# A recommendation tower on one core: the end of each tile's second layer moved into the next tile, a different split of the looked-up fields, and a new order of the first two tiles

## Chip, core and metric

The kernel runs on one core of a Trainium2 chip. The core has five engines that run their own instruction streams and meet at semaphores: TensorE (PE, matrix products; PEld is its weight load), VectorE (DVE), ScalarE (ACT), GpSimd (POOL) and SyncE (SP, which here only issues DMAs). The metric is the device time of one execution in microseconds (us), the median of several runs; less is better.

## What is computed

For each of 1024 samples, 26 rows of 32 numbers are looked up, one in each table, and two layers of field interactions are formed and summed over the 32 numbers. Three dense layers follow.

```python
e  = stack([tbl_f[ids[:, f]] for f in range(26)], axis=1)       # (1024, 26, 32)
x1 = einsum('bik,bjk,hij->bhk', e, e, W1) + b1[None, :, None]   # 128 outputs
x2 = einsum('bik,bjk,hij->bhk', x1, e, W2) + b2[None, :, None]  # 128 outputs
z  = sum(concatenate([x1, x2], axis=1), axis=-1)                # (1024, 256)
h  = maximum(concatenate([z, dense_ctx], axis=1) @ W_top1 + b_top1, 0)
h  = maximum(h @ W_top2 + b_top2, 0)
y  = h @ W_top3                                                 # (1024, 1)
```

## The kernel before

The batch is cut into 8 tiles of 128 samples. The sum over the 32 numbers makes everything linear in the sums over k of products of two and three fields. So the two weight tensors are folded once, at the start (`s1`, `u_mem`, the adds of line 588, then transposes on PE into `wr_mem`), and each tile forms the products of three fields summed over k (`sums`) and multiplies them by the folded weights.

One tile goes through the engines like this.

- POOL gathers the rows of the tables, one indirect DMA for each field (line 400): 26 for tiles 0 and 1, 18 for tiles 2 to 7. The other 8 fields of the later tiles, those with small tables (the hot fields), are looked up at the start by compares and matrix products: `make_one_hot(i)` on DVE (line 475, 8 compares for each field, in two halves) turns the ids of all six later tiles into ones and zeros, `hot(n)` on PE (line 820) multiplies them by the table, and `keep_hot(n)` on ACT keeps the result in `hot_feats`.
- DVE transposes the gathered rows (lines 486 and 488, in four groups of fields) and forms products of two fields, `pairs[1]` (`rows_of_m`) and `pairs[0]` (`rows_of_s` and the rows of b). Tiles 0 and 1 do this piecewise (`early_s`, `early_m`, `early_l`, `early_r`) between the compares and the adds of the folding, tiles 2 to 7 in `late_tile`. ACT copies the features into `blocks` (line 942), the moving operand.
- PE multiplies pairs by blocks (line 750): 13 fills of PSUM banks, 5 from `pairs[1]` and then 8 from `pairs[0]`. ACT drains every fill into `sums` (line 960).
- Five groups of moves inside SBUF, DMAs that SP issues in `move_sums`, rearrange `sums` so that the contraction uses more of the 128 rows: `pack`, the cross rows, and `host`, which puts rows of the first 5 fills into unused rows of 12 units of the last 8 fills.
- PE multiplies `sums` by the folded weights, 31 units, in three parts: `z2_packed` and `z2_first` (19 units), and `z2_last` (line 758 too, 12 units, after all `host` moves). `z1` is 3 more products.
- The dense layers of the tile before stand between: `hidden1` (lines 787 and 788) after the first 5 fills of the next tile, with the add and the rectifier on DVE (line 584) and ACT (line 973), and `hidden2` (line 797) after `z2_first`.

The order on each engine is the order in which the code is written; there is no scheduler. A tile on PE is: 5 fills, `hidden1` of the tile before, 8 fills, `z2_packed`, `z2_first`, `hidden2` of the tile before, `z2_last`, `z1`. On SP the ids of tile t+2 (`load_ids`) stand before the moves of tile t.

```python
HOT0 = 2                                              # hot fields serve tiles 2 to 7
HOST_RECT = (BB_RECT, ONE_S, HOSTED)                  # rows 79 to 115
HOST_SPARE = (ROWS[0], P, HOSTED + BH * BH)           # rows 123 to 128
HOST_ONES = (ONE_S, ROWS[0], ROWS[1] - SS)            # rows 115 to 123, after the cross rows were read
```

Of the kernel before, what the change touches and what calls it, by code (L numbers as in the profile page):

```python
# [11 lines left out]
P = 128  # L12
# [14 lines left out]
HOT0 = 2  # L27
# [3 lines left out]
HOT_GROUPS = ((0, 1), (2, 3), (4, 5), (6,), (7,))  # L31
# [3 lines left out]
assert sorted(ORDER) == list(range(FIELDS)) and [i for g in HOT_GROUPS for i in g] == list(HOT)  # L35

# [77 lines left out]
P2_FILLS = sum(c for c, _, _ in FILLS)  # L114

# [22 lines left out]
def dlrm_tower(nc, ids, hot_ids, table_row, tables, dense_t, w1, w2_t, vectors, wt1, wt2, out):  # L138
    with ExitStack() as ctx:
# [43 lines left out]
        def parts_in(flat):  # L183
            return [flat[:, h * PART_W:(h + 1) * PART_W].rearrange("p (c n) -> p c n", c=PART_CHUNKS)
                    for h in range(HOT_PARTS)]
# [5 lines left out]
        one_hot = (own_parts, sum_parts, weight_parts, own_parts, own_parts, u_parts, own_parts, u_parts)  # L191
# [32 lines left out]
        def hot_ps(n, i):  # L224
            at = HOT_GROUPS[n].index(i) * HOT_N
            return banks[:, HOT_BANKS[n], at:at + HOT_N]
# [50 lines left out]
        PACK_DMAS, HOST_DMAS = 2, 3  # L277
# [11 lines left out]
        def _(sp):  # L289
            def load_hot_ids(i):  # L290
                if i >= HOT_SLOTS:
                    sp.wait_ge(hot_ready, (i + 1 - HOT_SLOTS) * HOT_PARTS)
                sp.dma_start(hot_idx[:, i % HOT_SLOTS, :], hot_ids[i:i + 1, :].broadcast_to([P, HOT_W])).then_inc(
                    hot_ids_loaded[i], 16)
# [46 lines left out]
            def move_sums(g, t):  # L341
                sp.wait_ge(bank_drained, fill(g, t, P2_FILLS))
                pack(sums, packed_moved)
                sp.dma_start(sums[MB:CROSS_ROWS[1], CROSS_UNIT + 1, :],
# [7 lines left out]
                host(sums, hosted_moved, *HOST_SPARE)  # L352
# [34 lines left out]
        def _(pool):  # L387
# [6 lines left out]
            def gather(g, t, late=False):  # L394
                pool.wait_ge(ids_loaded[t % 2], (g + (t // 2 + 1)) * 16)
                pool.sem_inc(gather_started, 1)
                for n in LATE if late else range(len(GROUPS)):
                    done = (late_gathered if late else gathered)[t % 2][n]
                    for f in GROUPS[n]:
# [7 lines left out]
            gather(0, HOT0, late=True)  # L407
# [6 lines left out]
        def _(dve):  # L414
# [44 lines left out]
            def make_one_hot(i, parts=range(HOT_PARTS)):  # L459
# [3 lines left out]
                if one_hot[i] is weight_parts:  # L463
# [613 lines left out]
```

## Time and profile before

| | |
|---|---|
| median of 3 runs | 266.39 us (264.44 to 266.42) |
| profiled execution | 265.89 us, of which the span of the profile 264.1 us |
| PE busy | 238.8 us, 90% of the span |
| POOL busy | 161.9 us, 61% |
| DVE busy | 154.3 us, 58% |
| ACT busy | 126.0 us, 48% |
| granted clock of TensorE | full in all 40 slices of the span |

The span is what the engines' records cover; 1.8 us of the execution lie around it. Busy shares are averages over a start of some 88 us, in which the weights are folded and the hot fields are looked up, and six tiles that follow at an even pace.

### The profile page before, as it was taken

Reading aid. Unit: us, or ns where it says so; the run is one execution under the profiler, and the core shown is the slowest. Engines: PE = TensorE matmul, PEld = TensorE weight load, DVE = VectorE, ACT = ScalarE, POOL = GpSimd, SP = SyncE. Lnnn points to the kernel's source line nnn. Section 1 sums busy time; section 2 is a strip of 40 time slices with the busy share of each in tenths; the row PEclk is TensorE's granted clock in tenths of the full one; section 3 lists DMA queues with packets and bytes.
Section 4 is the critical chain, followed back from the end, with each engine's and each line's share of the span. In section 5 each row is a group of like instructions: output and inputs, shape, how many; then the busy total and the mean of one; then the engine's idle time right before and its main releaser. Section 6 shows DMA issues by size and latency. Waiting matters only on the chain.

```text
span 264.1 us, 6222 instructions
## 1 busy us (share of the span) xinstructions
PE 238.8 (90%) x2491; PEld 218.8 (83%) x2491; DVE 154.3 (58%) x422; ACT 126.0 (48%) x240; POOL 161.9 (61%) x167
## 2 busy tenths in 40 slices
PE   0999896798986899899989989998999899899996
PEld 0466393797875889899979989998999899899994
DVE  7699999999958957605911960592097039401001
ACT  0577722658150627444814763482456247345222
POOL 6777777788777777777777777777777710000000
PEclk9999999999999999999999999999999999999999
DMA  5951100611458120302211230212022010201100
GB/s 153 300 164 52 33 19 12 157 47 29 122 116 259 14 56 17 71 15 53 57 33 26 46 74 12 55 27 64 13 56 68 13 43 6 54 0 43 49 10 1
DMA packets 14786, 16.12 MB, mean 61 GB/s; under 512 B 4910, under 2 KB 12626, under 8 KB 14763
## 3 DMA queue, kind: packets, MB, share of 16 engines
q1 hardware_dynamic: 9643, 13.17, 17.9%
q0 software_dynamic: 5120, 2.63, 5.9%
q8 instruction: 16, 0.26, 0.4%
q14 instruction: 7, 0.06, 0.1%
HBM read 10.10 MB, written 0.00 MB: 38 GB/s over the span
## 4 chain that ended last, share of the span: by engine, by line
PE 55%; DMA 19%; DVE 12%; SPq 4%; ACT 4%; POOL 3%; issue 2%; POOLq 0%
PE banks L750 34%; DMA sums<-sums 14%; PE banks L758 9%; DVE one_hot L475 4%; POOL rows L400 3%; PE banks L787 2%; PE banks L788 2%; DVE u_mem L588 2%; DMA rows<-in_tbl,idx 2%; SPq L347 2%; DVE wr_mem L475 2%; DMA hot_idx<-in_hot_ids 2%; PE banks L820 2%; ACT sums L960 1%; ACT wr_mem L1008 1%
## 5 line engine op out<-in xcount | busy, mean ns | idle before, releaser
L400 POOL DMA_INDIRECT rows<-in_tbl,idx x160 | 160.3, 1002 | 49.5 <-issue 47.8
L750 PE MATMUL banks<-blocks,pairs 128*123 128x108 f32 (+1 forms) x1024 | 92.1, 250 | 2.9 <-ACT blocks L942 2.0
L750 PEld LDWEIGHTS banks<-blocks,pairs 128*123 128x123 f32 (+1 forms) x1024 | 91.1, 168 | 3.9 <-ACT blocks L942 2.4
L960 ACT ACTIVATE sums<-banks 123x432 f32<-123x432 f32 (+2 forms) x104 | 55.6, 538 | 43.5 <-PE banks L750 38.8
L758 PE MATMUL banks<-sums,wr_mem 115*128 115x128 f32 (+3 forms) x496 | 59.3, 277 | 7.7 <-DMA sums<-sums 6.9
L758 PEld LDWEIGHTS banks<-sums,wr_mem 115*128 115x128 f32 (+3 forms) x496 | 56.7, 192 | 9.7 <-DMA sums<-sums 8.4
L584 DVE TENSOR_TENSOR h_sb<-banks,h_dense 128x512 f32<-128x512 f32 x7 | 4.8, 692 | 70.0 <-PE banks L788 70.0
L942 ACT ACTIVATE blocks<-feats 32x832 f32<-32x832 f32 (+2 forms) x40 | 31.0, 774 | 15.0 <-DVE banks L488 14.6
L505 DVE TENSOR_TENSOR pairs<-banks,feats 128x512 f32<-128x512 f32 (+3 forms) x32 | 33.8, 1056 | 0.0
L499 DVE TENSOR_TENSOR pairs<-banks,feats 128x128 f32<-128x128 f32 (+8 forms) x116 | 30.6, 331 | 0.1
L475 DVE TENSOR_SCALAR one_hot<-hot_idx,row_sb 125x768 f32<-125x768 int32 x32 | 19.0, 663 | 6.2 <-DMA hot_idx<-in_hot_ids 6.2
L736 PE MATMUL banks<-s,wr_mem 128*128 128x358 f32 x52 | 17.0, 489 | 0.0
L820 PE MATMUL banks<-one_hot,hot_tables 125*32 125x192 f32 x256 | 11.6, 328 | 5.4 <-DVE one_hot L475 4.6
L736 PEld LDWEIGHTS banks<-s,wr_mem 128*128 128x128 f32 x52 | 10.6, 203 | 7.2 <-issue 1.5
L588 DVE TENSOR_TENSOR u_mem<-u_mem 128x24 f32<-128x24 f32 (+19 forms) x89 | 16.0, 255 | 0.0
L486 DVE STREAM_TRANSPOSE feats<-rows 128x192 f32<-128x192 f32 (+1 forms) x26 | 14.1, 542 | 3.2 <-DMA rows<-in_tbl,idx 3.2
L820 PEld LDWEIGHTS banks<-one_hot,hot_tables 125*32 125x32 f32 x256 | 8.3, 110 | 8.8 <-DVE one_hot L475 4.1
L719 PE MATMUL banks<-dense_sb,wt_d 128*128 128x512 f32 x16 | 9.1, 720 | 6.1 <-DMA dense_sb<-in_dense_t 6.1
L968 ACT ACTIVATE z_sb<-banks 128x128 f32<-128x128 f32 x7 | 1.9, 277 | 25.8 <-PE banks L779 25.8
L935 ACT ACTIVATE u_mem<-banks 128x358 f32<-128x358 f32 x26 | 12.2, 469 | 4.1 <-PE banks L736 0.9
L797 PE MATMUL banks<-h_sb,wt_sb 128*128 128x128 f32 x112 | 13.7, 275 | 0.0
L797 PEld LDWEIGHTS banks<-h_sb,wt_sb 128*128 128x128 f32 x112 | 13.1, 192 | 0.0
(68 smaller groups left out, 184.8 us busy)
## 6 DMA issues: line engine op xcount, KB each, us to landing
hot_idx<-in_hot_ids SPq DMA_DIRECT2D x8, 384.0 KB, 5.3
rows<-in_tbl,idx POOLq DMA_INDIRECT x160, 2.3
sums<-sums SPq DMA_DIRECT2D x8, 216.0 KB
hot_tables<-in_tbl SPq DMA_DIRECT2D x8, 125.0 KB
sums<-sums SPq DMA_DIRECT2D x8, 120.0 KB
wr_mem<-in_w_t SPq DMA_DIRECT2D x1, 896.0 KB, 9.0
wr_mem<-in_w_t SPq DMA_DIRECT2D x1, 768.0 KB, 5.7
sums<-sums SPq DMA_DIRECT2D x8, 90.0 KB
```

What stands on the lines that cost most here:

```text
L400: pool.indirect_dma_start(rows[t % 2][:, f * K:(f + 1) * K], None, tables[f], bass.IndirectOffsetOnAxis(ap=idx[t % 2][:, f:f + 1], axis=0) ...
L475: last = dve.tensor_scalar(one_hot[i][h][0:size, c, :], hot_idx[0:size, i % HOT_SLOTS, :], row_sb[0:size, k:k + 1], None, ALU.is_equal)
L499: last = dve.tensor_tensor(places[:, :, :, at:at + n - d], upper[:, :, :, 0:n - d], lower[:, :, :, d:n], ALU.mult)
L505: return dve.tensor_tensor(to[:, :, row:row + na * nb].rearrange("p r (a b) -> p r a b", b=nb), feats_ps[:, b:b + nb, :].rearrange("p (o b ...
L588: return dve.tensor_tensor(to, to, part, ALU.add)
L736: pe.matmul(banks[:, U_RING[n % len(U_RING)], 0:US], w2_sb[:, j, :], s1[:, 0:US], start=True, stop=True).then_inc(u_made, 1)
L750: last = pe.matmul(banks[0:ROWS[c], RING[k % 3], (r - r0) * width:(r - r0 + 1) * width], pairs[c][:, r, :], blocks[:, r, :, COL0[c]:COL0[c ...
L758: last = pe.matmul(z_ps[:, 1, :], wr[0:n, unit, :], sums[0:n, unit, :], start=(start and unit == units[0]), stop=(unit == Z2_LAST[-1]))
L797: last = pe.matmul(h2_ps[:, m, :], wt2_sb[:, c, m * P:(m + 1) * P], h1_sb[:, c, :], start=(c == 0), stop=(c == TOP1 // P - 1))
L820: last = pe.matmul(hot_ps(n, i)[q * K:(q + 1) * K, :], hot_tables[0:size, i, k, :], one_hot[i][h][0:size, c, q * HOT_N:(q + 1) * HOT_N], s ...
L942: last = act.activation(blocks[part, :, q, 1 + lo:1 + hi], feats[part, :, lo:hi], ACT.Copy)
L960: act.activation(sums[0:ROWS[c], UNIT0[c]:UNIT0[c] + COLS[c], r0 * Q:(r0 + n) * Q].rearrange("w c (r q) -> w c r q", q=Q), banks[0:ROWS[c] ...
```

## The change

There are four edits.

1. **The last units move.** `z2_last` and `z1` of tile t-1 no longer end that tile on PE: they stand behind the first 5 fills of tile t. `hidden1` moves from behind the 5 fills to behind the fourth of the 8 (`H1_AT`). On ACT `keep_z` and `keep_h1` follow, the first drain of a tile waits for the moves of the tile before, and the one pass of copies into `blocks` becomes two. On SP the cross rows of a tile wait for `z1` of the tile before. The last tile goes through the same function.
2. **Moves merged.** The three `host` moves of a tile become two (36 rows, and 13 rows after the cross rows were read), those of the weights one.
3. **Four hot fields serve five tiles.** Fields 4 to 7 are looked up by compares for tiles 3 to 7 only, 640 columns and not 768; tile 2 gathers these four fields, so POOL issues 22 gathers for it. The groups of hot fields on PE are (0, 1), (2), (3), (4, 5), (6, 7).
4. **The first two tiles reordered on DVE.** The compares of field 3 move behind the folding, the last transposes of tile 0 before most of the folding, and the compares of fields 6 and 7 behind all of tile 1.

```diff
-HOT0 = 2
+HOT_FROM = (2, 2, 2, 2, 3, 3, 3, 3)
+HOT0 = min(HOT_FROM)
+HOT_EARLY = HOT_FROM.count(HOT0)
-HOT_GROUPS = ((0, 1), (2, 3), (4, 5), (6,), (7,))
+HOT_GROUPS = ((0, 1), (2,), (3,), (4, 5), (6, 7))
...
+HOST = (BB_RECT, P, HOSTED)
 HOST_RECT = (BB_RECT, ONE_S, HOSTED)
-HOST_SPARE = (ROWS[0], P, HOSTED + BH * BH)
-HOST_ONES = (ONE_S, ROWS[0], ROWS[1] - SS)
+HOST_ONES = (ONE_S, P, HOSTED + BH * BH)
...
+H1_AT, H1_KEPT_AT = P2_FILLS + 3, P2_FILLS + 5
...
-            def move_sums(g, t):
+            def move_sums(g, t, before=True):
                 sp.wait_ge(bank_drained, fill(g, t, P2_FILLS))
                 pack(sums, packed_moved)
+
+                if before:
+                    sp.wait_ge(z_made, g * 2 + t)
...
                 host(sums, hosted_moved, *HOST_RECT)
-                host(sums, hosted_moved, *HOST_SPARE)
...
             load_ids(0, 0)
+            load_hot_tables(2)
             load_hot_ids(4)
-            load_hot_tables(2)
             load_hot_tables(3)
-            load_hot_ids(5)
             sp.wait_ge(turn_kept, PACKED_TURNS)
             pack(wr, weights_moved)
-            host(wr, weights_moved, *HOST_RECT)
-            host(wr, weights_moved, *HOST_SPARE)
-            host(wr, weights_moved, *HOST_ONES)
-            move_sums(0, 0)
+            host(wr, weights_moved, *HOST)
+            load_hot_ids(5)
+            move_sums(0, 0, before=False)
...
-            gather(0, HOT0, late=True)
+            gather(0, HOT0, late=True, first=range(HOT_EARLY, SS))
...
             early_l(0)
-            make_one_hot(3)
             dve.wait_ge(folds, 2)
             two_of_b(M0, MS, 1)
-            early_r(0)
             two_of_m_by_b(1)
             within_m(1)
+            early_r(0)
...
+            turn_s(1)
+            make_one_hot(3)
+            early_s(1)
             make_one_hot(4)
-            early_s(1)
-            make_one_hot(5)
             early_m(1)
             early_l(1)
+            make_one_hot(5)
+            early_r(1)
             make_one_hot(6)
-            early_r(1)
             make_one_hot(7)
             add_dense(0, 0)
             dve.wait_ge(hot_kept, len(HOT_GROUPS))
-            late_tile(0, HOT0)
+            late_tile(0, HOT0, first=True)
...
             def tile(g, t, first=False):
-                for k in range(len(FILLS)):
+
+                for k in range(P2_FILLS):
                     sums_fill(g, t, k)
-                    if k == P2_FILLS - 1:
+                if not first:
+                    z2_last(g, t - 1)
+                    z1(g, t - 1, z_ps[:, 0, :]).then_inc(z_made, 1)
+                for k in range(P2_FILLS, len(FILLS)):
+                    sums_fill(g, t, k)
+                    if k == H1_AT:
...
                 hidden2(g, t - 1, first)
-                z2_last(g, t)
-                z1(g, t, z_ps[:, 0, :]).then_inc(z_made, 1)
...
             def drains(g, t, first=False):
+
+                act.wait_ge(hosted_moved, (g * 2 + t) * (16 * HOST_DMAS))
+                act.wait_ge(cross_m_moved, (g * 2 + t) * 16)
                 for k in range(len(FILLS)):
                     drain(g, t, k)
-                    if first and k == P2_FILLS - 1:
+                    if k == P2_FILLS - 1 and not first:
+                        keep_z(g, t - 1)
+                    if k == H1_AT and first:
+                        keep_h1(g, t - 1)
                         keep_hot(len(HOT_GROUPS) - 1)
-                    if k == len(FILLS) - 4:
+                    if k == H1_KEPT_AT and not first:
                         keep_h1(g, t - 1)
 
-            def tile(g, t):
-                keep_z(g, t - 1)
-                drains(g, t)
-                columns(g, t + 1, 3, 0, FIELDS).then_inc(blocks_made, 1)
+            def tile(g, t, first=False):
+                drains(g, t, first)
+                first_columns(g, t + 1)
+                last_columns(g, t + 1)
                 keep_h2(g, t - 1)
```

How this stands on the engines is shown at two places. The first is PE from the end of tile 1 into tile 2. Line 750 (780 after the change) are the fills, 758 (788) the units of z2, 777 and 779 (807 and 809) `z1`, 787 and 788 (817 and 818) `hidden1`, 797 (827) `hidden2`. Before:

```order
34 L758 MATMUL banks<-sums,wr_mem 128x128 x19
35 L797 MATMUL banks<-h_sb,wt_sb 128x128 x8
36 L758 MATMUL banks<-sums,wr_mem 128x128 x12
37 L777 MATMUL banks<-sums,wr_mem 128x128
38 L779 MATMUL banks<-sums,wr_mem 128x128 x2
39 L750 MATMUL banks<-blocks,pairs 75x72 x32
40 L787 MATMUL banks<-z_sb,wt_z 128x128
```

The same place after the change:

```order
35 L788 MATMUL banks<-sums,wr_mem 128x128 x19
36 L827 MATMUL banks<-h_sb,wt_sb 128x128 x8
37 L780 MATMUL banks<-blocks,pairs 75x72 x32
38 L788 MATMUL banks<-sums,wr_mem 128x128 x12
39 L807 MATMUL banks<-sums,wr_mem 128x128
40 L809 MATMUL banks<-sums,wr_mem 128x128 x2
41 L780 MATMUL banks<-blocks,pairs 123x108 x16
42 L817 MATMUL banks<-z_sb,wt_z 128x128
```

The 12 units and `z1` went behind the 32 products of the first 5 fills, and half of the 8 fills went ahead of `hidden1`.

The second place is DVE at the last groups of tile 1: line 475 (493) are compares, 486 and 488 (507 and 509) the transposes, 499 and 505 (520 and 526) the pair products. Before:

```order
166 L475 TENSOR_SCALAR one_hot<-hot_idx,row_sb 125x768 x8
167 L486 STREAM_TRANSPOSE feats<-rows 128x6x32
168 L488 STREAM_TRANSPOSE banks<-rows 128x192
169 L499 TENSOR_TENSOR pairs<-banks,feats 128x32x6
170 L499 TENSOR_TENSOR pairs<-banks,feats 128x32x5
171 L499 TENSOR_TENSOR pairs<-banks,feats 128x32x4
172 L499 TENSOR_TENSOR pairs<-banks,feats 128x32x3
173 L499 TENSOR_TENSOR pairs<-banks,feats 128x32x2
174 L499 TENSOR_TENSOR pairs<-banks,feats 128x32
175 L505 TENSOR_TENSOR pairs<-banks,feats 128x32x36
176 L475 TENSOR_SCALAR u_mem<-hot_idx,row_sb 125x768 x8
177 L584 TENSOR_TENSOR h_sb<-banks,h_dense 128x512
```

After the change:

```order
165 L493 TENSOR_SCALAR one_hot<-hot_idx,row_sb 125x640 x8
166 L507 STREAM_TRANSPOSE feats<-rows 128x6x32
167 L509 STREAM_TRANSPOSE banks<-rows 128x192
168 L520 TENSOR_TENSOR pairs<-banks,feats 128x32x6
169 L520 TENSOR_TENSOR pairs<-banks,feats 128x32x5
170 L520 TENSOR_TENSOR pairs<-banks,feats 128x32x4
171 L520 TENSOR_TENSOR pairs<-banks,feats 128x32x3
172 L520 TENSOR_TENSOR pairs<-banks,feats 128x32x2
173 L520 TENSOR_TENSOR pairs<-banks,feats 128x32
174 L526 TENSOR_TENSOR pairs<-banks,feats 128x32x36
175 L493 TENSOR_SCALAR u_mem<-hot_idx,row_sb 125x640 x8
176 L493 TENSOR_SCALAR one_hot<-hot_idx,row_sb 125x640 x8
```

The compares ahead of the last transposes of tile 1 were those of field 6 and are now those of field 5, and the compares of fields 6 and 7 stand in a row behind them.

## Rows read from the trace of the kernel before

**Rows 1.** The page, busy us, share of the span, number of instructions: PE.

```profile
PE 238.8 (90%) x2491; PEld 218.8 (83%) x2491; DVE 154.3 (58%) x422; ACT 126.0 (48%) x240; POOL 161.9 (61%) x167
```

**Rows 2.** Waits of PE from 110 us on: total us, times, longest.

```profile
PE banks L758 <- DMA sums<-sums: 5.9, 6, 1.2
```

**Rows 3.** The chain that ended last, from 205 us: start us, us, what.

```profile
205.63 2.94 PE banks L758 x24
...
209.24 4.32 PE banks L750 x64
...
215.39 6.88 PE banks L750 x64
...
222.85 0.76 SPq L347
...
223.65 2.69 DMA sums<-sums
...
228.99 2.94 PE banks L758 x24
...
232.60 4.32 PE banks L750 x64
...
245.62 4.26 PE banks L758 x38
249.88 1.79 PE banks L797 x16
...
252.34 2.95 PE banks L758 x24
255.29 0.22 PE banks L898 x2
```

**Rows 4.** Timeline of ACT, tile 1: start, us, the copies into blocks, idle before.

```profile
75.83 3.06 ACT L942 ACTIVATE blocks<-feats 32x640 f32<-32x640 f32 x4
...
85.90 1.56 ACT L942 ACTIVATE blocks<-feats 32x192 f32<-32x192 f32 x4 [4.02 <-DVE banks L488]
```

**Rows 5.** Timeline of DVE, 39 to 105 us.

```profile
39.27 4.86 DVE L475 TENSOR_SCALAR one_hot<-hot_idx,row_sb 125x768 f32<-125x768 int32 x8
...
48.48 9.84 DVE L588 TENSOR_TENSOR u_mem<-u_mem 128x48 f32<-128x48 f32 x44
...
58.24 4.31 DVE L475 TENSOR_SCALAR one_hot<-hot_idx,row_sb 125x768 f32<-125x768 int32 x8
...
80.15 4.99 DVE L475 TENSOR_SCALAR one_hot<-hot_idx,row_sb 125x768 f32<-125x768 int32 x8 [3.67 <-DMA hot_idx<-in_hot_ids]
85.06 0.54 DVE L486 STREAM_TRANSPOSE feats<-rows 128x192 f32<-128x192 f32 x1
...
101.06 0.54 DVE L486 STREAM_TRANSPOSE feats<-rows 128x192 f32<-128x192 f32 x1 [1.85 <-DMA rows<-in_tbl,idx]
...
104.65 0.41 DVE L491 COPY pairs<-banks 128x256 f32<-128x256 f32 x1
```

**Rows 6.** Timeline of PE, 47 to 110 us.

```profile
47.70 11.45 PE L750 MATMUL banks<-blocks,pairs 128*75 128x72 f32 x128 [2.01 <-ACT blocks L942]
...
77.56 2.94 PE L758 MATMUL banks<-sums,wr_mem 128*128 128x128 f32 x24 [1.00 <-DMA sums<-sums]
...
87.56 4.51 PE L750 MATMUL banks<-blocks,pairs 128*75 128x72 f32 x64 [0.86 <-issue]
...
107.79 1.95 PE L797 MATMUL banks<-h_sb,wt_sb 128*128 128x128 f32 x16
```

**Rows 7.** Timeline of POOL, start, us: one gather of tile 1, three of tile 2.

```profile
57.16 6.21 POOL L400 DMA_INDIRECT rows<-in_tbl,idx  x1 [0.30 <-issue]
...
77.57 0.94 POOL L400 DMA_INDIRECT rows<-in_tbl,idx  x1 [0.31 <-issue]
...
81.31 0.95 POOL L400 DMA_INDIRECT rows<-in_tbl,idx  x1 [0.30 <-issue]
...
98.79 0.94 POOL L400 DMA_INDIRECT rows<-in_tbl,idx  x1 [0.30 <-issue]
```

More of the change, by code:

```diff
@@ L35, with hot_n @@
 assert sorted(ORDER) == list(range(FIELDS)) and [i for g in HOT_GROUPS for i in g] == list(HOT)
+def hot_n(i):
+    return (TILES - HOT_FROM[i]) * R
+HOT_AT = [Q * sum(hot_n(j) for j in range(i)) for i in HOT]
 def triangle(n):
@@ L392, in _, with gather @@
                                base=0, pattern=[[-1, P]], channel_multiplier=1).then_inc(ident_made, 1)
-            def gather(g, t, late=False):
+            def gather(g, t, late=False, first=()):
                 pool.wait_ge(ids_loaded[t % 2], (g + (t // 2 + 1)) * 16)
                 pool.sem_inc(gather_started, 1)
-                for n in LATE if late else range(len(GROUPS)):
+                for n, fields in enumerate(GROUPS):
                     done = (late_gathered if late else gathered)[t % 2][n]
-                    for f in GROUPS[n]:
+                    for f in fields if n or not late else first:
                         pool.indirect_dma_start(
@@ L462, in make_one_hot @@
                     dve.wait_ge(row_loaded, 16)
[L463 removed]
+                if hot_parts[i] is weight_parts:
                     dve.wait_ge(u_kept, FIELDS)
[L466 removed]
+                if hot_parts[i] is u_parts:
                     dve.wait_ge(turn_made, TURNS)
[L468 removed]
+                before = [j for j in range(i) if hot_parts[j] is hot_parts[i]]
                 size = tables[i].shape[0] // HOT_CHUNKS
@@ L479, in transpose @@
             def transpose(g, t, n, late=False):
-                if late:
+                fs = slice(GROUPS[n].start, GROUPS[n].stop)
+                if late and n == 0:
+                    fs = slice(HOT_EARLY, SS)
+                    dve.wait_ge(late_gathered[t % 2][n], 16 * (SS - HOT_EARLY))
+                elif late:
                     dve.wait_ge(late_gathered[t % 2][n], (g + t // 2) * (16 * len(GROUPS[n])))
@@ L564, in early_r, with late_tile @@
                 last_rows_of_b()
-            def late_tile(g, t):
+            def late_tile(g, t, first=False):
                 feats_free(g, t)
-                hot = hot_feats[:, :, bass.ds(g * (2 * R) + (t - HOT0) * R, R)]
-                dve.tensor_copy(feats[:, :, 0:SS].rearrange("p r f -> p f r"), hot)
-                dve.tensor_copy(feats_ps[:, 0:SS, :], hot).then_inc(feats_made[0], 1)
+                n = HOT_EARLY if first else SS
+                hot = hot_feats[:, 0:n, bass.ds(g * (2 * R) + (t - HOT0) * R, R)]
+                dve.tensor_copy(feats[:, :, 0:n].rearrange("p r f -> p f r"), hot)
+                last = dve.tensor_copy(feats_ps[:, 0:n, :], hot)
+                if first:
+                    transpose(g, t, 0, late=True)
+                else:
+                    last.then_inc(feats_made[0], 1)
                 for n in LATE:
@@ L883, in _ @@
                     tile(g, t)
+            tile(*LAST)
             g, t = LAST
-            for k in range(len(FILLS)):
-                sums_fill(g, t, k)
-                if k == P2_FILLS - 1:
-                    hidden1(g, t - 1)
-            z2_packed(g, t)
-            z2_first(g, t)
-            hidden2(g, t - 1)
             z1(g, t, banks[:, Z1_BANK, 0:P]).then_inc(last_z1_made, 1)
@@ L1018, in _ @@
             keep_hot(3)
-            drains(0, 1, first=True)
-            columns(0, 2, 3, 0, FIELDS).then_inc(blocks_made, 1)
-            keep_h2(0, 0)
+            tile(0, 1, first=True)
             tile(0, 2)
```

42 lines of the change are left out of this document (23 added, 19 removed).

## The prediction

> **What bounds the kernel now.** I read the page first: PE is busy for 90% of the span [rows 1]. So a gain must come out of PE's idle time, out of work taken from it, or out of an earlier start. Then the waits of PE. From 110 us on there is one kind, six waits of 5.9 us together, of `z2_last` for the moves inside `sums` [rows 2]. Then the chain of work that ended last, to see what those waits hang on. In a tile it runs from PE's last fill over one drain, SP's issue of the cross rows at 222.85, their landing, the last `host` move and its landing to `z2_last` at 228.99 [rows 3]. PE has only 19 units and `hidden2` to put into that stretch: 215.39 + 6.88 = 222.27 to 228.99 is 6.72 us, and 4.26 + 1.79 = 6.05 us of work stand in it. The tile before lasted from 209.24 to 232.60, 23.36 us. At the start, the first fills begin at 47.70, behind a wait for the copies into `blocks`, and those of tile 1 at 87.56 [rows 6]. Last I looked at POOL, which nobody waits for long: the transposes of tile 2's last group waited 1.85 us for gathers [rows 5]. This is the one to watch when PE comes earlier.
>
> **Edit 1, the last units.** A tile on PE is then 4.32 (5 fills) + 3.61 (`z2_last` and `z1`, 228.99 to 232.60) + 6.88 (8 fills) + 1.83 (`hidden1`, 213.56 to 215.39) + 4.26 + 1.79 = 22.69 us [rows 3]. No work is added; only the wait goes. The moves land 6.72 us behind the last fill, thus 16.64 + 6.72 = 23.4 us into the tile, and PE wants them 4.3 us into the next one, at 27.0: 3.6 us of cover. What is late next? Four steps within one tile, counted from its first fill. (a) ACT's copies for the next tile are two passes now, 3.06 + 1.56 = 4.62 us [rows 4]. Behind a last drain at about 17.2 they end at 21.8; PE wants them at 22.69, which leaves 0.9 us. (b) DVE's `late_tile` stands behind the add of `hidden1`, now 13.2 us into the tile. Its transposes and first products took 3.59 us (101.06 to 104.65 [rows 5]), with the copies and two earlier transposes about 6.2; `pairs[1]` is there at 19.5, 3 us early. (c) ACT's first drain waits for the moves, 23.4, when the first fill is full at 23.6: nothing, and two free banks behind it. (d) SP holds the cross move behind `z1`, 7.9 us into the tile, and everything queued on SP behind it waits for drains at 17.2 anyway. So I cost the move at nothing and take the wait off: five periods, from tile 2 to tile 7, at 22.69 us.
>
> The last tile gets 3.61 us of `z2_last` and `z1` of tile 6. From its first fill to the end of the span it takes 22.69 + 0.67 (`z1`, 251.67 to 252.34) + 2.95 + 8.8 (255.29 to 264.1) = 35.1 us, and the moves land at 23.4, just when `z1` is done [rows 3].
>
> **Edits 2 and 4, the start.** The compares of field 3 (4.86 us) leave the place ahead of tile 0's last transposes and seven adds come in, at 9.84 / 44 = 0.22 us each [rows 5]: 3.3 us earlier, so tile 0's fills start at 44.4. Drains, transposes of the weights and the moves follow by the same 3.3 us; the folding on DVE ends 4.86 earlier, at 53.4, and is not late. SP issues two weight moves and one of `sums` fewer, at some 0.76 us each, and one load of ids more ahead of `sums`; I count 1 us. So `z2_last` of tile 0, at 77.56 [rows 6], starts at 73.3 to 74.3, `z1` ends at about 77.5, and the products of fields 4 and 5 take under 3 us: tile 1 can start at 80 to 81. On DVE its last transposes, 85.06, lose the 3.67 us wait for the ids of field 6 [rows 5] and come 4.9 us earlier with the folding, while three sets of compares stay ahead of them: 76.5, copies done by 79. I take 81.0 for tile 1, against 87.56. From there to the end of `hidden2` were 107.79 + 1.95 - 87.56 = 22.2 us [rows 6] with the same parts in it. PE is ready for tile 2 at 103.2.
>
> **Edit 3, four gathers more.** The shorter compares and products come to some 2 us on DVE and 1 on PE, inside the sum above. The gathers are the price. Tile 2's 18 went from 77.57 to 98.79 [rows 7], (98.79 - 77.57) / 17 = 1.248 us apart. With 22, the last starts 21 x 1.248 = 26.2 us behind the first. From that start to the end of the first products of tile 2 were 104.65 - 98.79 = 5.86 us [rows 5, 7]. When does the first start? POOL never waits for anybody before it, but one gather of tile 1 took 6.21 us and not 0.94 [rows 7], while DVE ran compares from 58.24 on, directly behind adds [rows 5]. It ended at 63.37, after the eight compares.
>
> So the row shows a gather that stood through eight compares. The Trainium skill (SBUF — State Buffer, "Who interferes with whom") says that GpSimd and a VectorE instruction in a two-port mode share a port pair as an exclusive lock, and whoever comes second is blocked for the whole instruction. By that rule alone a gather waits for one compare, 4.31 / 8 = 0.54 us, and the first gather of tile 2 comes at about 73, whatever the order; here it waited for all eight, so rule and row differ.
>
> The bounds are therefore no such stall, 77.57 - 5.27 = 72.3, and the same stall, 77.57. The compares of field 6, from 80.15, ran beside a gather of 0.95 us at 81.31 [rows 5, 7], and the new order has transposes, not adds, ahead of every set but the early one of field 2. I take 72.3. Then the last gather of tile 2 starts at 98.5, `pairs[1]` is there at 104.4, and PE, ready at 103.2, waits 1.2 us. Afterwards POOL needs 18 x 1.248 = 22.5 us for a tile and PE 22.7, so POOL keeps just ahead.
>
> **Sum.** 104.4 + 5 x 22.69 + 35.1 = 253.0 us of span. Outside it lie 265.89 - 264.1 = 1.8 us: 254.8, and with a few tenths for gathers that land unevenly **255.0 us**. The profiled run stands 0.5 us under the median of 266.39, which is within the three runs' spread, so I take it for the median too.
>
> **Rivals.**
> - *The stall of the gather stays* (field 3's compares catch one): first gather at 77.57, `pairs[1]` of tile 2 at 109.7, everything after by 5.3 later: 260.3 us. For it: it is in the trace. Against it: one set in eight.
> - *The gathers do not bind*, because they land sooner or the slow gathers beside the adds get fewer: tile 2 at 103.2, 253.8 us.
> - *The change does not do what it says*: the wait for moves only turns into one for `blocks` (0.9 us of room in (a)). Each microsecond beyond it counts five times; with PE's old period of 23.6, 255.0 + 5 x 0.95 = 259.8 us.
> - *Slower*: gathers stand still through all compares that run beside them. The five sets behind the folding are some 8 x 0.54 x (1 + 4 x 640 / 768) = 18.7 us, the last two without a break. Then the first gather of tile 2, or those within it, are late by up to 18.7: 273.7 us. It decides from 11 us of standstill on (266 us). Against it: the gather of 0.95 us at 81.31, beside the compares of field 6 [rows 5, 7].
>
> **How the numbers follow.** The forecast has 0.53, the stall 0.22, gathers not binding 0.07, the turned wait 0.08, slower 0.05, anything else 0.05. The forecast's own spread is about 1.5 us. The range runs from 252.5, under the case in which gathers do not bind, to 261.5, over the stall and the turned wait; beyond it are the standstill and rest, about 0.13. One per cent, 2.7 us, is about what a measurement of this kernel can tell from no change. Faster by more than that, below 263.7: 0.89; the standstill at its lower prices and the rest give 0.06 for within, 0.05 for slower.
>
> **What the next profile would show.** PE's row of waits for `sums` from 110 us on should be gone, a tile last 22.7 us, the first fills start near 44.4 and those of tile 1 near 81. If I am right about POOL, PE waits about a microsecond for `pairs` at tile 2 and the first gather of tile 2 starts near 72; a 6 us gather beside compares would show the stall. A PE wait for `blocks` at every tile would show the turned wait. The prediction is wrong if tile 2 starts far from 104, or if the even tiles do not lie 22.7 us apart.

## The result and the profile after

The changed kernel takes 257.65 us (median of 4 runs, 257.21 to 260.25) against 266.4 (264.44 to 267.38): a ratio of 0.971, 95% interval 0.966 to 0.976. The forecast was 255.0, range 252.5 to 261.5. The profiled run took 258.01 us, span 256.2. Runs more than 1.5% above the fastest of their kernel are left out of all ratios, so a ratio can lie off the quotient of two medians.

The page's busy line, which answers to [rows 1], and all waits of PE from 100 us on, which answer to [rows 2]:

```profile
PE 236.5 (92%) x2491; PEld 220.1 (86%) x2491; DVE 151.0 (59%) x424; ACT 131.4 (51%) x264; POOL 164.3 (64%) x171
```

```profile
PE banks L780 <- DVE pairs L526: 2.1, 1, 2.1
```

The six waits for moves are gone from this list; it has a single wait, of another kind, for the pairs ahead of tile 2. The chain of the last tile, against [rows 3] (start us, us, what):

```profile
221.24 4.32 PE banks L780 x64
225.55 2.73 PE banks L788 x24
...
239.00 2.67 DMA sums<-sums
...
241.69 2.74 DMA sums<-sums
...
244.47 2.94 PE banks L788 x24
```

`z2_last` of tile 6 (225.55) runs straight behind the 5 fills of tile 7; in the last tile the chain still runs through the moves, but PE stands idle for them for only some 0.1 us. PE's timeline, against [rows 6]: tile 0, `z2_last` of tile 0, the hot products ahead of tile 1, tile 1, the hot products inside it, `hidden2` of tile 0, tiles 2 and 3 (in brackets, the idle time before, and what ended it).

```profile
43.65 11.45 PE L780 MATMUL banks<-blocks,pairs 128*75 128x72 f32 x128 [3.10 <-ACT blocks L970]
...
73.21 4.57 PE L788 MATMUL banks<-sums,wr_mem 128*128 128x128 f32 x24 [2.81 <-DMA sums<-sums]
...
78.37 2.38 PE L850 MATMUL banks<-u_mem,hot_tables 125*32 125x160 f32 x64
80.57 2.36 PE L850 MATMUL banks<-one_hot,hot_tables 125*32 125x160 f32 x64
82.86 8.01 PE L780 MATMUL banks<-blocks,pairs 128*75 128x72 f32 x96
...
92.60 2.38 PE L850 MATMUL banks<-u_mem,hot_tables 125*32 125x160 f32 x64
94.80 2.36 PE L850 MATMUL banks<-one_hot,hot_tables 125*32 125x160 f32 x64
...
104.87 1.95 PE L827 MATMUL banks<-h_sb,wt_sb 128*128 128x128 f32 x16
108.89 4.51 PE L780 MATMUL banks<-blocks,pairs 128*75 128x72 f32 x64 [2.07 <-DVE pairs L526]
...
131.33 4.48 PE L780 MATMUL banks<-blocks,pairs 128*75 128x72 f32 x64
```

A tile lasts 131.33 - 108.89 = 22.44 us. Two things stand out: `z2_last` of tile 0 took 4.57 us where [rows 6] have 2.94, and tile 2 waits 2.07 us for its pairs. Stretches of 1 us around that `z2_last` (window: length, busy us and instructions of PE, PEld, DVE, ACT, POOL, then the granted clock, DMA share, GB/s):

```profile
73.00:74.00 1.00, 0.79 (x3) 0.80 (x4) 1.00 (x4) 0.99 (x2) 0.69 (x2) 0.61 0.28 74
74.00:75.00 1.00, 1.00 (x7) 1.00 (x6) 1.00 (x3) 0.02 (x1) 1.00 (x1) 0.50 0.55 103
75.00:76.00 1.00, 1.00 (x7) 1.00 (x6) 0.90 (x2) 0.00 (x0) 0.70 (x2) 0.50 0.69 198
76.00:77.00 1.00, 1.00 (x8) 1.00 (x8) 0.00 (x0) 0.00 (x0) 0.70 (x2) 0.69 1.06 334
77.00:78.00 1.00, 1.00 (x11) 1.00 (x11) 0.00 (x0) 0.00 (x0) 0.70 (x2) 1.00 1.05 270
```

The granted clock is at 0.50 (1.2 GHz) for some 3 us behind a wait of 2.81 us. The wait at tile 2 is read on DVE and POOL, against [rows 5] and [rows 7]. On DVE: the adds, then the last transposes of tile 1 and of tile 2, both behind gathers. On POOL: a slow gather beside the adds, tile 2's first gather and its last.

```profile
44.43 9.00 DVE L616 TENSOR_TENSOR u_mem<-u_mem 128x96 f32<-128x96 f32 x37
...
80.22 0.58 DVE L507 STREAM_TRANSPOSE feats<-rows 128x192 f32<-128x192 f32 x1 [4.32 <-DMA rows<-in_tbl,idx]
...
105.07 0.55 DVE L507 STREAM_TRANSPOSE feats<-rows 128x192 f32<-128x192 f32 x1 [5.01 <-DMA rows<-in_tbl,idx]
```

```profile
44.78 2.36 POOL L418 DMA_INDIRECT rows<-in_tbl,idx  x1 [0.31 <-issue]
...
75.37 0.94 POOL L418 DMA_INDIRECT rows<-in_tbl,idx  x1 [0.30 <-issue]
...
102.39 0.94 POOL L418 DMA_INDIRECT rows<-in_tbl,idx  x1 [0.30 <-issue]
```

ACT's copies, against [rows 4], end at 82.67 for tile 1, 0.19 us before PE begins it, and at 130.54 for tile 3, 0.8 us before PE begins that one:

```profile
81.10 1.57 ACT L970 ACTIVATE blocks<-feats 32x192 f32<-32x192 f32 x4 [1.96 <-DVE banks L509]
...
125.92 4.62 ACT L970 ACTIVATE blocks<-feats 32x640 f32<-32x640 f32 x8
```

**Where the time came from**, by the two spans (264.1 and 256.2, 7.9 us): the last tile starts at 221.24 instead of 232.60 [rows 3], 11.4 us earlier, and takes 34.96 instead of 31.5 us, since it has `z2_last` and `z1` of tile 6 in it. How much of the 11.4 is the start? In the kernel before, `hidden2` of tile 0 ended at 109.74 [rows 6], and `z2_last` and `z1` of tile 1 followed; now tile 2 begins at 108.89. So the start as a whole gives 0.85 us, and seven of the 7.9 us come behind it. Which edit gives what was then tried.

### The profile page after: what moved, and what is told of

It is laid out like the page before. It is cut to its first block, busy times and chain, and to the rows that moved or that the text cites. A ratio compares the mean times of both kernels' runs of the same rounds, so it can differ in the third digit from the quotient of the medians.

```text
span 256.2 us, 6245 instructions
## 1 busy us (share of the span) xinstructions
PE 236.5 (92%) x2491; PEld 220.1 (86%) x2491; DVE 151.0 (59%) x424; ACT 131.4 (51%) x264; POOL 164.3 (64%) x171
## 4 chain that ended last, share of the span: by engine, by line
PE 54%; POOL 30%; issue 9%; DMA 4%; DVE 1%; ACT 0%; SPq 0%; POOLq 0%
POOL rows L418 30%; PE banks L780 26%; PE banks L788 16%; PE banks L827 3%; PE banks L817 2%; DMA sums<-sums 2%; PE banks L818 2%; PE banks L809 1%; DMA rows<-in_tbl,idx 1%; DVE pairs L526 1%; PE banks L938 1%; DMA idx<-in_ids 1%; PE banks L833 1%; PE banks L807 1%; PE banks L930 0%
## 5 line engine op out<-in xcount | busy, mean ns | idle before, releaser
L418 POOL DMA_INDIRECT rows<-in_tbl,idx x164 | 162.7, 992 | 50.7 <-issue 49.7
L780 PE MATMUL banks<-blocks,pairs 128*123 128x108 f32 (+1 forms) x1024 | 93.2, 250 | 5.2 <-ACT blocks L970 3.1
L788 PE MATMUL banks<-sums,wr_mem 115*128 115x128 f32 (+3 forms) x496 | 60.5, 281 | 4.2 <-DMA sums<-sums 3.2
L788 PEld LDWEIGHTS banks<-sums,wr_mem 115*128 115x128 f32 (+3 forms) x496 | 58.3, 196 | 5.1 <-DMA sums<-sums 3.3
L970 ACT ACTIVATE blocks<-feats 32x640 f32<-32x640 f32 (+1 forms) x64 | 36.3, 568 | 12.7 <-DVE banks L509 12.1
L507 DVE STREAM_TRANSPOSE feats<-rows 128x192 f32<-128x192 f32 (+2 forms) x27 | 14.6, 542 | 21.9 <-DMA rows<-in_tbl,idx 21.9
L493 DVE TENSOR_SCALAR one_hot<-hot_idx,row_sb 125x768 f32<-125x768 int32 (+1 forms) x32 | 17.4, 614 | 3.0 <-DMA hot_idx<-in_hot_ids 3.0
L749 PEld LDWEIGHTS banks<-dense_sb,wt_d 128*128 128x128 f32 x16 | 3.5, 223 | 9.8 <-DMA dense_sb<-in_dense_t 6.2
L509 DVE STREAM_TRANSPOSE banks<-rows 128x192 f32<-128x192 f32 (+2 forms) x27 | 11.7, 432 | 0.0
```

The lines of the kernel that those rows point to most:

```text
L418: pool.indirect_dma_start(rows[t % 2][:, f * K:(f + 1) * K], None, tables[f], bass.IndirectOffsetOnAxis(ap=idx[t % 2][:, f:f + 1], axis=0) ...
L493: last = dve.tensor_scalar(one_hot(i, h, c), hot_idx[0:size, i % HOT_SLOTS, 0:Q * hot_n(i)], row_sb[0:size, k:k + 1], None, ALU.is_equal)
L507: dve.transpose(feats[:, :, fs].rearrange("p r f -> p f r"), rows[t % 2][:, fk].rearrange("p (f k) -> p f k", k=K))
L780: last = pe.matmul(banks[0:ROWS[c], RING[k % 3], (r - r0) * width:(r - r0 + 1) * width], pairs[c][:, r, :], blocks[:, r, :, COL0[c]:COL0[c ...
L788: last = pe.matmul(z_ps[:, 1, :], wr[0:n, unit, :], sums[0:n, unit, :], start=(start and unit == units[0]), stop=(unit == Z2_LAST[-1]))
L970: last = act.activation(blocks[part, :, q, 1 + lo:1 + hi], feats[part, :, lo:hi], ACT.Copy)
```

## The experiments

Three theories stood after the first look. **E**: edit 1 brings the gain. **G**: in the changed kernel the gathers set when tile 2 begins, so what edits 2 and 4 win ahead of it is lost there. **C**: an earlier start makes PE's idle stretches longer, and the granted clock falls behind them. The rival to E was that the start brings as much as edit 1, as the prediction's sum has it.

**1. Edit 1 alone, and the rest alone** (before in that session: 265.38).

```diff
-HOT_FROM = (2, 2, 2, 2, 3, 3, 3, 3)        # edit1_alone: edits 2 to 4 undone
+HOT_FROM = (2, 2, 2, 2, 2, 2, 2, 2)
+                host(sums, hosted_moved, *HOST_SPARE)
...
-                if not first:              # no_edit1: the tile as before
-                    z2_last(g, t - 1)
...
+                z2_last(g, t)              # and SP, ACT and the last tile with it
```

> Edit 1 on the kernel before, with the old moves, the old split of the hot fields and the old order of the first two tiles. Theory G (tile 2 starts when its last gathers have become products, so most of the earlier start of edits 2 to 4 is lost there): PE leaves hidden2 of tile 0 at about 110 as before, the products of tile 2 have been there since 105, no wait; then five periods of 22.4 and a tail of 35: span 257.2, time 259.0 us, within 1.5 us of the changed kernel. Rival (the earlier start counts in full, 3 us or more): 261 us or more.

Measured: 257.26 us (256.71 to 257.58), ratio 0.970 [0.966, 0.974].

> Edits 2 to 4 without edit 1: z2_last and z1 end their own tile again, behind the wait for the moves. Theory G: the wait of about 1 us is back in every tile, period 23.6, tile 2 starts at about 110.7 instead of 114.4 in the kernel before; span 260.4, time 262.2 us. Then the two parts alone give 4 and 7 us and together 8.75, not 11. Rival (the parts add up, no overlap): 266.4 - (8.75 - 7.4) = 265 us.

Measured: 268.36 us (266.82 to 270.55), ratio 1.014 [1.008, 1.021]. So edit 1 is the whole gain, and edits 2 to 4 add nothing to it; without it they are a loss of about 1.4%, which neither side had expected. One part lies in the moves. The cross move and the move behind it, which now carries 13 rows, are shown below for one tile; in the same tile of the kernel before they took 2.87 and 2.76 us. Over six tiles, from 104 us on, the cross moves come to 17.1 us here and 17.0 before, the moves behind them to 17.6 and 16.3. PE's waits for them grow by as much, from 4.8 to 6.1 us, five times each from 112 us on. The size alone does not make a move slow (in the last tile it took 2.73).

```profile
176.46 2.82 DMA sums<-sums
...
179.30 3.34 DMA sums<-sums
```

The other part is that the start wins hardly anything here. Tile 1 began at 85.43, 0.1 us behind its copies into `blocks` (85.33) and 2.1 us earlier than before; some 1.75 us of that went to the hot products inside tile 1, which are of two fields now, and tile 2 began at 113.87, against 114.21. The granted clock differs too: it is 0.999 to 1.0 in the runs of edit1_alone and 0.975 to 0.987 in those of no_edit1, where the fills of tile 0 and `z2_last` of tile 0, both behind a wait, each took 1.6 us longer than in the kernel before:

```profile
44.41 13.04 PE L778 MATMUL banks<-blocks,pairs 128*75 128x72 f32 x128 [4.13 <-ACT blocks L970]
...
75.20 4.58 PE L786 MATMUL banks<-sums,wr_mem 128*128 128x128 f32 x24 [2.92 <-DMA sums<-sums]
```

The standing gather of [rows 7] is there with edit 1 alone, beside the compares of field 4 behind the adds (POOL, then DVE of edit1_alone):

```profile
56.62 6.23 POOL L421 DMA_INDIRECT rows<-in_tbl,idx  x1 [0.30 <-issue]
```

```profile
57.70 4.33 DVE L496 TENSOR_SCALAR one_hot<-hot_idx,row_sb 125x768 f32<-125x768 int32 x8
```

**2. Do the gathers set tile 2?** None of them extra, seven instead of four, the adds beside them left out, and the compares back behind the adds.

```diff
-HOT_FROM = (2, 2, 2, 2, 3, 3, 3, 3)
+HOT_FROM = (2, 2, 2, 2, 2, 2, 2, 2)        # no_extra_gathers
+HOT_FROM = (2, 3, 3, 3, 3, 3, 3, 3)        # seven_extra_gathers
...
-            two_of_b(0, SS, 0)             # adds_left_out: these and the rest up to s_m_b(1)
-            two_of_s(M0, MS, W_P2 + SM, MS, 0)
...
-            turn_s(1)                      # compares_behind_adds
             make_one_hot(3)
+            turn_s(1)
```

> The changed kernel with all eight hot fields serving six tiles (768 columns), so POOL has 18 gathers for tile 2 and not 22. Theory G: the products of tile 2 are there 5 us earlier, at 103.7; PE's own readiness, 106.8 plus 0.8 for wider products, then decides: tile 2 starts at 107.6 instead of 108.9, time 256.5 us, 1 us less than the changed kernel, and the PE wait for pairs at tile 2 is gone. Rival P (PE's readiness decides anyway): 0.8 us slower than the changed kernel, 258.5 us.

Measured: 260.9 us (259.14 to 263.05), ratio 0.985 [0.981, 0.990]. The wait at tile 2 is gone, as G wants, but the whole is slower: clock 0.98, the fills of tile 0 took 13.04 us instead of 11.45 and `z2_last` of tile 0 4.32.

> The changed kernel with seven of eight small fields gathered for tile 2 instead of four (three gathers more on GpSimd's queue before the late ones, compares of three more fields on 640 columns). Theory G (the gathers set when tile 2 can begin): the last gather of tile 2 about 3 x 1.25 = 3.75 us later, tile 2 at about 112.6, total 261 to 262, with a wait of 5 to 6 us before tile 2 for the pairs. Rival (gathers have slack, the PE chain sets tile 2): within 0.7 us of the changed kernel, 257 to 258.5.

Measured: 264.28 us (263.05 to 265.08), ratio 0.996 [0.992, 1.000]. The last gather of tile 2 starts at 106.57, 4.2 us later than with four:

```profile
107.30 1.95 PE L827 MATMUL banks<-h_sb,wt_sb 128*128 128x128 f32 x16
113.08 1.16 PE L780 MATMUL banks<-blocks,pairs 128*75 128x72 f32 x10 [3.83 <-DVE pairs L526]
```

G holds in its size (tile 2 at 113.1, forecast 112.6); the time is 2 us above the forecast, at a clock of 0.966 to 0.980 in the four runs: behind the wait of 3.83 us the first 64 matmuls of tile 2 took 6.11 us and not 4.51.

> The changed kernel without the 35 folding adds that follow the first last_rows_of_b of tile 0 on VectorE (that part of the work is missing, the weights are wrong by it). Theory A (the long two-input adds are what made six gathers take 1.2 to 2.4 us there, and that delay reaches tile 2): no gather over 1.2 us between 44 and 53 us, first gather of tile 2 at 71.8 instead of 75.4, its last landing at about 101.5, no wait for pairs before tile 2, which begins when hidden2 of tile 0 ends; 254 to 256. Rival (those gathers are slow for another reason, for example the transfers of that stretch): gathers of 1.2 to 2.4 us remain, tile 2 at 108 to 109, 257 to 258.

Measured: 258.18 us (257.03 to 259.3), ratio 0.973 [0.966, 0.979]. The gathers did what theory A says: after one of 1.82 us at 43.89, beside two adds that stayed, all up to 62 us run at 0.94 or 0.95, the first of tile 2 is at 71.3, the last at 98.53, and PE goes into tile 2 at 108.03 without a wait.

```profile
43.89 1.82 POOL L418 DMA_INDIRECT rows<-in_tbl,idx  x1 [0.30 <-issue]
46.01 0.94 POOL L418 DMA_INDIRECT rows<-in_tbl,idx  x1 [0.30 <-issue]
```

The time was missed: PE came late itself, with `z2_last` of tile 0 at 5.49 us behind a wait of 2.54.

> The changed kernel with the compares of field 3 directly behind the adds of the folding, the transposes of tile 1 behind them. Theory L (a gather in flight when compares follow adds without a break stands until the last compare): one gather of 5 to 6 us near 54 us, the compares at 0.54 us each, everything of tile 2 later by some 4 us: 261.5 us. Rival (the standing gather of the kernel before hung on its phase, not on the order): no gather over 2.5 us, 257.7 us.

Measured: 266.47 us in the middle of ten runs. Three took 257.51 to 261.26, and the ratio of 0.977 [0.970, 0.984] is theirs alone; seven took 264.55 to 268.84, about as long as the kernel before. The profiled run (258.91) has no gather over 1.98 us from 40 us on, although the compares stand right behind adds. Whether a standing gather makes the long runs of this kernel was not seen.

**3. Does the clock take the rest?** Matmuls without a reader fill PE's two idle stretches.

```diff
             hot(1)
+            for n in range(7):
+                pe.matmul(banks[:, RING[2], 0:256], wt1_d[:, 0:P], dense_sb[:, 0:256], start=True, stop=True)
             for k in range(len(FILLS)):
                 sums_fill(0, 0, k)
...
             z2_packed(0, 0, start=False)
+            for n in range(6):             # the same matmul
             z2_last(0, 0)
```

> The changed kernel plus matmuls whose results nobody reads: seven of 128x256 on TensorE just before its wait for the blocks of tile 0 (3.10 us idle in the changed kernel) and six just before its wait for the moves of tile 0 (2.81 us idle), put there to keep TensorE at work. Theory C (the time after an idle stretch is lost to the granted clock): clock 1.0, the first five fills of tile 0 and z2_last of tile 0 (4.57 us in the changed kernel) back at 2.94 us, tile 1 begins 2 to 3 us before 82.9, and the runs lie within 1 us of each other; tile 2 still begins at 108 to 109 because its gathers end then, so 256.5 to 258, no run above 258.5. Rival (the clock falls for another reason than the idle stretch): z2_last still 4.3 to 4.6 us, clock .98 to .99, 257 to 261 with the same spread as before, or later by what the added matmuls take.

Measured: 258.65 us (257.47 to 261.85), ratio 0.974 [0.971, 0.978], clock 0.986 to 1.0. In the profiled run (259.28) `z2_last` is back at 2.94 us and was not waited for. Still nothing is won, since others are not ready. Tile 1 waits 1.70 us and begins at 82.78, where the changed kernel has 82.86; ACT's last copies for it end at 82.69, 0.1 us before:

```profile
82.78 7.98 PE L780 MATMUL banks<-blocks,pairs 128*75 128x72 f32 x96 [1.70 <-issue]
```

```profile
81.13 1.56 ACT L974 ACTIVATE blocks<-feats 32x192 f32<-32x192 f32 x4 [3.83 <-DVE banks L509]
```

So the fall of the clock at `z2_last` of tile 0 cost the changed kernel's profiled run only some 0.1 us at the start of tile 1: the copies, which stand behind tile 1's gathers, would have held it anyway. Tile 2 waits 1.91 us for its gathers, and now the clock falls there:

```profile
108.00:109.00 1.00, 0.37 (x5) 0.40 (x6) 1.00 (x4) 0.00 (x0) 0.93 (x1) 0.98 0.07 16
109.00:110.00 1.00, 1.00 (x11) 1.00 (x10) 1.00 (x5) 0.00 (x0) 0.77 (x1) 0.50 0.12 16
...
112.00:113.00 1.00, 1.00 (x15) 1.00 (x14) 1.00 (x3) 0.59 (x1) 0.69 (x2) 0.82 0.09 16
```

The first 64 matmuls of tile 2 take 6.11 us there, and 4.51 in the changed kernel.

> The same added matmuls in the version in which all eight hot fields serve six tiles (no extra gathers; it took 260.9 in the middle of its runs, at a clock of 0.98). Theory C with the gathers as the second bound: fills of tile 0 11.45 instead of 13.04 us, z2_last 2.94 instead of 4.32, tile 2 at about 107.2 instead of 110.2 and no gather in its way, so 255.5 to 257 and below after_fed by 1 to 2 us. Rival (the gathers don't bound tile 2 in the changed kernel, the PE chain does): same time as after_fed within 0.5 us. Rival (clock falls anyway): 259 to 261.

Measured: 256.45 us (254.82 to 257.98), ratio 0.967 [0.963, 0.971], clock 0.999 to 1.0 in all runs. With G and C both removed, tile 2 starts at 105.82, 3.1 us before that of the changed kernel:

```profile
42.96 11.45 PE L780 MATMUL banks<-blocks,pairs 128*75 128x72 f32 x128 [0.79 <-ACT blocks L974]
...
72.29 2.94 PE L788 MATMUL banks<-sums,wr_mem 128*128 128x128 f32 x24
...
105.82 4.48 PE L780 MATMUL banks<-blocks,pairs 128*75 128x72 f32 x64
```

Against no_extra_gathers the added matmuls bring the ratio from 0.985 to 0.967 and the fills of tile 0 from 13.04 to 11.45 us. In the rows this accounts for 3.0 of the 4.3 us by which tile 2 begins earlier (1.6 at the fills, 1.4 at `z2_last`); the rest lies between the two, where PE waits for moves. Over all traces: with the added matmuls ahead of them, the fills of tile 0 took 11.45 us in five of five; without them, in the new order of the start, in two of seven, and 13.04 to 14.36 in the other five. That is C, as far as it can be shown by feeding PE. What it is worth against edit 1 alone is not settled: its interval, 0.966 to 0.974, overlaps that of this version, and five of the six runs here took 256.36 to 257.98, longer than the profiled one (254.82).

**4. Work instead of filling.** In bestA the products of field 4 move into the second stretch; in the `_top` versions two loads of 512 KB come earlier on SP. All are without extra gathers.

```diff
+            load_hot_tables(4)             # bestA: also groups (4,), (5,), (6, 7)
...
             z2_packed(0, 0, start=False)
+            hot(3)
             z2_last(0, 0)
             z1(0, 0, z_ps[:, 0, :]).then_inc(z_made, 1)
-            hot(3)
+            hot(4)
...
             load_hot_tables(3)
+            sp.dma_start(wt1_z[:, :, :], ...).then_inc(top_loaded, 16)     # _top: moved up from
+            sp.dma_start(wt2_sb[:, :, :], ...).then_inc(top_loaded, 16)    # behind move_sums(0, 0)
             sp.wait_ge(turn_kept, PACKED_TURNS)
```

> All eight hot fields serve six tiles, the hot products of field 4 stand alone between z2_packed and z2_last of tile 0 (where TensorE waited 2.2 to 2.9 us for moves) instead of with field 5 inside tile 1, and seven added matmuls stand before the fills of tile 0. If both the clock and the wait are what the start loses: no drop of the granted clock, z2_last 2.94 us, tile 1's first fill about 81.5, tile 2 at about 105, total 254 to 255.5, the fastest so far. Rival (the compares of field 4 come too late, so that the products wait for VectorE at that place): a wait of 1 us or more before these products, total 256 to 258.

Measured: 256.65 us in the middle, three runs at 254.36 to 254.47 and three at 258.83 to 259.87; the ratio of 0.959 [0.956, 0.963] is that of the three short ones. The profiled run is one of the long ones; its chain shows what tile 1 waited for:

```profile
73.12 8.98 DMA wt_sb<-in_wt
82.09 1.74 issue
83.83 6.26 PE banks L781 x67
```

But ACT's last copies into `blocks` ended at 83.73, behind the load's landing at 82.09 and 0.1 us before PE began. The copies came last, as in after_fed, and the load alone doesn't explain that wait:

```profile
82.17 1.56 ACT L974 ACTIVATE blocks<-feats 32x192 f32<-32x192 f32 x4 [4.30 <-DVE banks L510]
```

> The version without extra gathers and with the added matmuls (256.45 in the middle of its runs, 254.8 in the profiled one), with the two loads of the top layers' weights (512 KB each) issued on SP's queue ahead of its wait for the turns, at about 44 us instead of 71.6 us, where the DMA engines are busy for less than a tenth. Theory T (in most runs these loads land last before tile 1: in the profiled run of after_fed they held tile 1 up by 1.7 us, in that of bestA_fed by 3.9): all runs within 0.8 us of 254.8, no wait before tile 1. Rival (the spread of 254.8 to 258 has another cause, such as the length of single gathers): the same spread and middle as no_extra_fed. Second rival (the loads collide there with the gathers of tile 1, which then set tile 1): 256 to 258 with a wait for blocks before tile 1.

Measured: 257.61 us (255.13 to 259.33), ratio 0.966 [0.960, 0.972]. Theory T falls as the cause of that kernel's spread: tile 1 follows without a wait, yet tile 0 started at 44.67, behind a gather that took 4.56 us from 29.47 on, and the moves of tile 0 were waited for by 2.1 us. The loads may touch tile 1 in another way: from the start of its last gather to the transposes of that group went 6.6 us in no_extra_fed and 4.6 here. This is one pair of traces and was not tested further. The new place was not as idle as expected: the DMA share there, from 44 to 46 us in no_extra_fed, was 0.91.

> The version with the products of field 4 ahead of z2_last of tile 0 (254.4 in three runs, 259.2 to 259.9 in the other three), with the same two loads at about 44 us. Theory T: the slower group of its runs is the load of the top weights that lands at 82.1 and an idle stretch of 3.9 us with a granted clock below 1 behind it; then all runs lie at 254 to 255 at clock 1.0. Rival (in its profiled run the blocks of tile 1 were ready only at 83.73, so VectorE and the gathers of tile 1 hold it up as much): tile 1 still waits, for blocks, and the two groups of runs remain.

Measured: 253.46 us (253.12 to 257.47; four of seven runs within 253.12 to 253.46), ratio 0.954 [0.949, 0.959], the fastest here. The load is no longer waited for; 0.86 us of waiting ahead of tile 1 remain (its copies end at 82.07, PE begins at 82.17). One run of seven is still at 257.47, so theory T's "all runs" missed, and since the interval overlaps bestA_fed's, no gain of the earlier loads is shown. Against no_extra_fed_top (0.960 to 0.972) the hot products in place of the added matmuls are a gain. The profiled run (256.23) is one of the longer ones too, and has that standing gather of tile 0 (POOL, then DVE):

```profile
29.18 4.56 POOL L419 DMA_INDIRECT rows<-in_tbl,idx  x1 [0.30 <-issue]
```

```profile
29.30 4.31 DVE L494 TENSOR_SCALAR wr_mem<-hot_idx,row_sb 125x768 f32<-125x768 int32 x8
```

> The fastest version so far (bestA_fed_top, 253.46 in the middle of its runs) without the seven added matmuls ahead of the fills of tile 0, so that TensorE is idle there for 4 to 5 us while it waits for the blocks of tile 0; nothing else differs. Theory C (an idle stretch of some 3 us costs granted clock behind it): the five first fills of tile 0 and those behind them take 13 to 14 us instead of 11.45, clock 0.98 to 0.99, the whole 255 to 257 with a wider spread. Rival (the added matmuls do nothing; the gain lies in the order of the products and the loads): 253 to 254 like bestA_fed_top.

Measured: 255.46 us (252.95 to 258.04), ratio 0.958 [0.951, 0.965]. The profiled run shows the fall, 13.04 us of fills behind an idle stretch of 3.34:

```profile
43.24 13.04 PE L781 MATMUL banks<-blocks,pairs 128*75 128x72 f32 x128 [3.34 <-ACT blocks L972]
```

Still that run took only 254.56: it has no standing gather at 29 us, its tile 0 began at 43.24 (44.46 in bestA_fed_top) and tile 1 at 80.94 (82.17). The intervals with and without the added matmuls overlap: in this version the clock's price at tile 0 is seen in the row, but not settled in the total.

## Why the prediction was right, and where it was not

- *Edit 1*: right. The waits are gone, the period is 22.44 us (forecast 22.69: behind no wait `z2_last` and `z1` take 225.55 to 228.95, 3.40 us, not 3.61), ACT's room is 0.8 us (0.9), from tile 7's first fill to the end 256.2 - 221.24 = 34.96 (35.1). edit1_alone shows that this edit alone gives 257.26.
- *Edits 2 and 4*: the first fills came at 43.65 (forecast 44.4). "I take 81.0 for tile 1" failed by 1.9 us, on two paths at once. On PE, 2.94 us for `z2_last` became 4.57, a drop of the granted clock of which it had no term, and the products of fields 4 and 5, put at under 3 us, took 4.5 (78.37 to 82.86): they are two fields, and 2 x 1.51 = 3.0 us was the time of the single field at this place in the kernel before. On the way to the copies, the last transposes came at 80.22 instead of 76.5, behind a wait of 4.32 us for gathers, and the copies ended at 82.67 instead of 79. after_fed takes the drop away and still begins tile 1 at 82.78. "With the same parts in it" failed by 1.8 us: the last hot group is two fields now and stands inside tile 1, so from tile 1's start to the end of `hidden2` are 106.82 - 82.86 = 23.96 us and not 22.2.
- *Edit 3*: the mechanism is right, the gathers set tile 2, and no gather stands through a whole set of compares. The term was mis-sized: tile 2 at 108.89 and not 104.4. The first gather came at 75.37 instead of 72.3 (six gathers beside the adds took 1.17 to 2.36 us; adds_left_out brings it to 71.3), the 21 steps took 27.0 instead of 26.2, and from the last gather to PE went 6.5 instead of 5.86 us: 3.1 + 0.8 + 0.6 = 4.5.
- *The sum*: 4.5 late at tile 2, 113.45 - 112.35 = 1.1 early in five periods, 0.1 in the last tile: 3.2 to 3.3 us, which is the profiled run's 258.01 against 254.8.
- *What the sum hid*: it let the start bring much of the gain. edit1_alone, with PE entering tile 2 at 107.83 and no wait, ends as early as the changed kernel. The sum has the start bring 109.74 - 104.4 = 5.3 us; the profile has 0.85. What edits 2 and 4 win on PE, 108.0 to 106.8 at the end of `hidden2`, edit 3's gathers take back. By the prediction's own sign ("if tile 2 starts far from 104") this part failed; the other sign, tiles 22.7 us apart, held.

None of the rivals came as described: the standing gather was not in this trace, PE does not wait for `blocks` from tile 3 on, and the gathers did bind. But 257.65 lies as far from the forecast of 255.0 as from the first rival's 260.3: the gathers brought tile 2's first gather 3.1 us late, where a standing one would have brought 5.3. That the time lies in the range rests in part on luck: the range was made wide for the stall and the turned wait, and another delay filled it.

The Trainium skill (SBUF — State Buffer, "Who interferes with whom") says that, of GpSimd and a VectorE instruction in a two-port mode, the one that comes second is blocked for the whole of the other's instruction; for a gather that would be one compare. Most rows agree (1.10 or 1.11 us beside compares of 0.5, from 84.1 to 90.9 us of the changed kernel); the gathers of 6.23 and 4.56 us stood through eight compares, and the measurement decides. Six sets of eight compares on 768 columns took 4.31 to 4.33 us, all beside a standing gather ([rows 5, 7], edit1_alone, and the set at 29.3 to 29.6 us in no_edit1, bestA_fed, no_extra_fed_top and bestA_fed_top); every other set of eight in one go took 4.78 to 5.11. So a set was some 0.5 to 0.8 us longer where gathers passed. What decides between the two stays open: in compares_behind_adds a gather that began beside the adds was through after 1.98 us.

## What to carry to other kernels

Work that waits for transfers in every tile is worth moving behind the next tile's independent work: the wait is saved once for each tile, and the trace tells beforehand how much cover is there. An earlier start is worth only what the second-latest supplier allows: before costing it, find the time at which each of the others (here the gathers, the copies, a weight load) would be ready. And an engine that arrives early and then idles can come out slower; filling the stretch with work that is due anyway took less time than filling it with matmuls that nobody reads (bestA_fed_top against no_extra_fed_top).

## What had not been expected of the hardware

- In or behind idle stretches of 1.9 to 4.1 us PE's granted clock was at 0.50 for about 3 us in some places (2.81 us: `z2_last` 4.57 us instead of 2.94; 1.91 us: 6.11 instead of 4.51), for longer in others (3.17 us in seven_extra_gathers: the fills of tile 0 took 14.36 us instead of 11.45), and stayed at 1.00 in others again (3.10 us ahead of the fills of tile 0, 2.07 ahead of tile 2, both in the changed kernel). The Trainium skill (TensorE: Matmul & The Clock Gate, "Part 1: The HAM clock gate (the "warmup" mystery)") says that how many of a kernel's first matmuls run at the lower clock varies from run to run; no trace here shows that for the first matmuls, since the granted clock is 1.00 at them in all (5 to 11 us). Of a fall in mid-kernel the rows show a like thing: 3.10 us of idling and no fall in one kernel, 3.17 us and a long one in another. That some kernels lie within 0.9 us (edit1_alone, clock 0.999 to 1.0) and others spread over 4 is in line with it, though gathers vary too.
- An indirect gather of 0.94 us takes 1.2 to 2.4 beside adds whose inputs both lie in SBUF, and 3.73 to 3.75 once in each of four traces (no_edit1, no_extra_gathers, after_fed, bestA_fed_top). With 35 of the adds gone it takes 0.94 there, but for one gather of 1.82 beside two adds that stayed (adds_left_out).
- Whether the gather at 29.2 to 29.5 us stands differs between profiles of nearly the same start: in four of the thirteen taken of kernels other than the one before it did, and tile 0 began at 44.41 to 44.67 there, at 42.37 to 44.22 in those others that have the new order of the start. Keeping the compares of field 2 away from the adds ahead of them is the step that was not tried.
